# Vision-transformer layer on eight cores: the first batch's second normalisation split between ScalarE and VectorE

**Trace summary.** How to read it: one execution, slowest core, us unless ns; L and a number is a source line. 1 busy time by engine, 2 the same in 40 slices (tenths; PEclk the granted TensorE clock), 3 DMA queues, 4 the chain that set the end, 5 groups by cost and what they waited for, 6 DMA issues and landing times.

```text
span 110.9 us, 1645 instructions; the slowest of 8 cores (109.5 to 110.9 us)
## 1 busy us (share of the span) xinstructions
PE 97.2 (88%) x508; PEld 51.0 (46%) x508; DVE 71.3 (64%) x238; ACT 39.7 (36%) x99; POOL 51.8 (47%) x54
## 2 busy tenths in 40 slices
PE   6795098897798999999999999999999999989920
PEld 6694097796544534443324433333523232237810
DVE  0588910599789797999934988534727554345282
ACT  0153051221298630402595020640531761340380
POOL 2223073000060899999530193367714678922250
PEclk9999656999999999999999999999999999999999
DMA  2999700000000000000000000000000002000002
GB/s 50 275 277 275 146 3 0 6 0 0 0 0 0 0 0 0 0 6 3 0 3 0 0 0 0 9 0 0 0 0 0 0 0 93 1 0 0 6 0 98
DMA packets 1915, 3.47 MB, mean 31 GB/s; under 512 B 369, under 2 KB 1138, under 8 KB 1778
## 3 DMA queue, kind: packets, MB, share of 16 engines
q1 hardware_dynamic: 1330, 2.79, 8.6%
q10 hardware_dynamic: 576, 0.57, 2.5%
HBM read 2.84 MB, written 0.52 MB: 30 GB/s over the span
## 4 chain that ended last, share of the span: by engine, by line
PE 69%; DMA 12%; DVE 11%; ACT 2%; issue 2%; POOL 2%; DVEq 0%
PE hid L1078 26%; PE py L1093 15%; PE m L1093 11%; DMA fixed_sb<-in_fixed 9%; DMA xin<-in_patches 3%; PE m L1129 2%; PE m L1042 2%; PE py L989 2%; PE py L959 2%; POOL egap L363 2%; DVE xn L727 2%; DVE h L698 1%; PE m L1054 1%; DVE halves L705 1%; PE hid L980 1%
## 5 line engine op out<-in xcount | busy, mean ns | idle before, releaser
L801 DVE SCALAR_TENSOR_TENSOR hg<-hid,nb,gt 128x512 f32<-128x512 f32 x35 | 25.4, 746 | 19.3 <-PE hid L1078 9.1
L1078 PE MATMUL hid<-xs,w1f 64*128 64x512 f32 x128 | 34.6, 622 | 0.0
L381 POOL TENSOR_TENSOR hg<-rl,gt 128x512 f32<-128x512 f32 x21 | 27.3, 1314 | 14.6 <-ACT rl L499 11.2
L499 ACT ACTIVATE rl<-hid,per_row_sb 128x512 f32<-128x512 f32 x21 | 14.4, 687 | 28.6 <-PE hid L1078 28.3
L1078 PEld LDWEIGHTS hid<-xs,w1f 64*128 64x128 f32 x128 | 11.8, 185 | 18.2 <-issue 11.4
L1093 PE MATMUL py<-hg,w2f 128*64 128x512 f32 (+1 forms) x80 | 17.4, 560 | 0.0
L1093 PE MATMUL m<-hg,w2f 128*64 128x512 f32 (+1 forms) x80 | 13.9, 473 | 0.0
L363 POOL TENSOR_TENSOR egap<-fixed_sb,gap 128x8 f32<-128x8 f32 x2 | 3.3, 1652 | 20.1 <-DVE gap L745 20.1
L1093 PEld LDWEIGHTS py<-hg,w2f 128*64 128x64 f32 x80 | 5.0, 136 | 9.0 <-issue 6.4
L1093 PEld LDWEIGHTS m<-hg,w2f 128*64 128x64 f32 x80 | 4.7, 136 | 7.6 <-issue 7.2
L795 DVE SCALAR_TENSOR_TENSOR hg<-hg,nb,gt 128x512 f32<-128x512 f32 x5 | 6.8, 1397 | 0.0
(11 more groups left out here) (147 smaller groups left out, 124.2 us busy)
## 6 DMA issues: line engine op xcount, KB each, us to landing
w1f<-in_w SPq DMA_DIRECT2D x1, 1024.0 KB, 10.7
w2f<-in_w SPq DMA_DIRECT2D x1, 512.0 KB, 6.9
xin<-in_patches ACTq DMA_DIRECT2D x1, 256.0 KB, 3.2
pos_in_sb<-in_pos SPq DMA_DIRECT2D x1, 256.0 KB, 3.6
xin<-in_patches SPq DMA_DIRECT2D x1, 256.0 KB, 4.8
out<-res SPq DMA_DIRECT2D x1, 256.0 KB, 2.0
out<-res SPq DMA_DIRECT2D x2, 128.0 KB, 1.8
fixed_sb<-in_fixed ACTq DMA_DIRECT2D x1, 204.0 KB, 10.1
```

What stands on the lines that cost most here:

```text
L381: nc.gpsimd.tensor_tensor(hg[g % HRING][:, :], relued(g)[:, :], gt[k][n][:, :], ALU.mult).then_inc(gated_pool, 1)
L499: nc.scalar.activation(relued(g)[:, :], hid[g % GROUP][:, :], ACT.Relu, bias=b1s[:, c:c + 1]).then_inc(relu_done, 1)
L801: nc.vector.scalar_tensor_tensor(hg[g % HRING][:, :], hid[g % GROUP][:, :], nb1[:, c:c + 1], gt[k][n][:, :], ALU.max, ALU.mult).then_inc(g ...
L1078: nc.tensor.matmul(hid[(g + n) % GROUP][:, :], w1f[rows, pair_of(c)], xs[k][rows, :], start=True, stop=True).then_inc(s_done, 1)
```

**Starting point.**

| | before |
|---|---|
| time, median of 3 runs | 114.13 us (113.41 to 114.49) |
| the profiled execution's own time | 112.73 us |
| its span on the slowest core (core 2) | 110.9 us |
| spans of all cores | 109.5 to 110.9 us |
| busy: TensorE / VectorE / GpSimd / ScalarE | 97.2 / 71.3 / 51.8 / 39.7 us |
| 16 to 24 us: TensorE / VectorE / ScalarE busy | 7.21 / 3.29 / 1.94 us |
| 24 to 30 us: TensorE / VectorE / ScalarE busy | 4.70 / 5.14 / 1.12 us |

**Reference program.**

```python
h = tok_ref(x, W, b, pos_embed)                 # patches @ W.T + b + positions, (16, 1024, 64)
h = h + attn_ref(layernorm(h), ...)             # attention without softmax, 8 heads
h = h + ffn_ref(layernorm(h), ...)              # 16 experts, the best 2 of each token
...
def layernorm(x):
    m, v = mean(x), var(x)                      # over the 64 channels
    return (x - m) / sqrt(v + 1e-5)
...
def ffn_ref(x, ...):
    top, idx = top_k(x @ gate_w + gate_b, 2)
    w = softmax(top)
    out = relu(x @ w1 + b1) @ w2 + b2           # for every expert
    y = x + sum(w * out[idx])
    return layernorm(y) * gamma + beta
```

**Patch.** For the first batch, the first four blocks are normalised by ScalarE in the form `rstd*h + shift`; VectorE computes the shift of these four blocks, and still normalises the last four. On ScalarE the four blocks stand between the square root of the first half and that of the second; on VectorE the first half's reciprocal and shift stand ahead of the second half's statistics. A semaphore of its own tells TensorE that the first half is there.

```diff
-            def normalise_again():
+            def normalise_again(k, halves_here):
 
-                act.wait_ge(rstd2_ready, 4)
-                act.wait_ge(shift2_ready, 1)
-                for t in range(T):
-                    last = nc.scalar.activation(xn[1][:, block_of(t)], h2[1][:, block_of(t)], ACT.Identity,
-                                                bias=shift2[1][:, t:t + 1], scale=rstd2[1][:, t:t + 1])
+                act.wait_ge(rstd2_ready, (1, 4)[k])
+                act.wait_ge(shift2_ready, k + 1)
+                for t in range(halves_here * T // 2):
+                    last = nc.scalar.activation(xn[k][:, block_of(t)], h2[k][:, block_of(t)], ACT.Identity,
+                                                bias=shift2[k][:, t:t + 1], scale=rstd2[k][:, t:t + 1])
                     if t % (T // 2) == T // 2 - 1:
-                        last.then_inc(xn_ready, 1)
+                        last.then_inc(xn_ready if k == 1 else first_xn_ready, 1)
...
             root_again(0, 0)
+            normalise_again(0, 1)
             root_again(0, 1)
             roots(1)
             copy_x(0, 0)
...
-            def shift_again():
-                dve.wait_ge(rstd2_ready, 4)
-                nc.vector.scalar_tensor_tensor(shift2[1][:, :], stats2[1][:, :, 0], -1.0, rstd2[1][:, :],
+            def shift_again(k):
+
+                its = its_blocks(0) if k == 0 else slice(0, T)
+                dve.wait_ge(rstd2_ready, (1, 4)[k])
+                nc.vector.scalar_tensor_tensor(shift2[k][:, its], stats2[k][:, its, 0], -1.0, rstd2[k][:, its],
                                                ALU.mult, ALU.mult).then_inc(shift2_ready, 1)
 
-            def normalise_again(half):
-                dve.wait_ge(rstd2_ready, half + 1)
-                for t in range(half * T // 2, (half + 1) * T // 2):
+            def normalise_half():
+                dve.wait_ge(rstd2_ready, 2)
+                for t in range(T // 2, T):
...
             add_attention(0, 1)
+            invert_again(0, 0)
+            shift_again(0)
             statistics_of_halves(0, 1)
-            invert_again(0, 0)
             statistics(0, 1)
-            normalise_again(0)
             invert_again(0, 1)
-            normalise_again(1)
+            normalise_half()
             sum_squares(1, 1)
...
-                pe.wait_ge(xn_ready, 2 * k + half + 1)
+                if (k, half) == (0, 0):
+                    pe.wait_ge(first_xn_ready, 1)
+                else:
+                    pe.wait_ge(xn_ready, 2 * k + half)
```

More of the change, by code:

```diff
@@ L192, in tower @@
         rstd2_ready, shift2_ready, xn_ready = sem("rstd2_ready"), sem("shift2_ready"), sem("xn_ready")
+        first_xn_ready = sem("first_xn_ready")
         x_turned, x_ready = sem("x_turned"), sem("x_ready")
@@ L556, in _ @@
                 if g == 25:
-                    normalise_again()
+                    normalise_again(1, 2)
                 if g == 27:
@@ L892, in _ @@
                     invert_again(1, 1)
-                    shift_again()
+                    shift_again(1)
                 if g == 28:
```

**Forecast.** Where the change acts, one chain mostly on VectorE was taken to bound the kernel. Taking 0.7 us off it was outweighed by waiting for the second square root, summing to +0.3 us: 114.4 us, range 113.5 to 115.1.

**Effect.** Run time went up by 1.2%.

The kernel became slower: the median of 26 executions each went from 114.02 to 115.06 us. The ratio is 1.012, with a 95% interval of 1.0065 to 1.0176. It is taken over the undisturbed executions only, and as some of these still have single cores at 1.2 GHz until 25 us or later, the medians of all executions and the lengths of the stages are given beside ratios from here on.

What follows compares the result with a forecast made beforehand.

Steps and rivals of the forecast that it cites:

- VectorE's chain: Before the gate matmuls: statistics, two normalisations, second batch's sums, ScalarE's copy bind; gains or losses reach the end almost undiminished.
- four blocks on ScalarE take 1.4 us: First batch's first half: eight such blocks take ScalarE 2.76 us, so four take about 1.4 us, ending at about 25.7.
- VectorE idles before the second half: First batch: VectorE waits some 0.6 us for the second square root, issued on ScalarE behind the four blocks.
- The sum of this step, +0.3 us: Second half's normalisation in the first batch starts at about 26.2 instead of 25.92 us, so +0.3 us.
- nothing is won at the first transposes: First batch: the first transposes still start near 25.8 us, so no gain there.
- no change that counts: Whole kernel: +0.3 us, 0.3% of the time; chance 0.84 for within 1%.
- a lower TensorE clock through longer idle time: Between transposes and gate matmuls: one 2.8 us slice does half its work, about 116.0 us; slower by over 1%: chance 0.11.

**Why the prediction missed.**

The main cause of the measured slowdown of 1.04 us is that the change shifts the later instructions to other places in two engines' programs: five more instructions on ScalarE, three fewer on VectorE. One later activation of ScalarE then starts 0.31 us late, which lengthens the way between the two batches' gate matmuls from 31.87 to 32.18 us, and an 8 KB instruction transfer moves from ahead of the last output into it, with which the end grows from 5.11 to 5.48 us. Shifting the two programs alone, with the old order of work, took the kernel from 114.10 to 115.06 us. The change with five idle instructions more, which give VectorE's later instructions their old place and move ScalarE's two further on, took 114.20 us. Their ratios to the kernel before, 1.004 (0.997 to 1.010) and 1.010 (1.001 to 1.018), do not tell the two apart. The stages do, on all eight cores, and so do mean spans of cores with a mean granted clock of 0.974 to 0.986: 110.87 +- 0.17 and 110.23 +- 0.11 us, against 109.97 +- 0.10 us before.

- The prediction had VectorE's chain bound the stage up to the gate matmuls, with TensorE only filling time. That was right on cores at full clock: 0.2 us of the chain arrived at the gate matmuls as 0.20 us. On cores at 1.2 GHz until 25 to 27 us it was not: there TensorE's own fillers end last (its first transposes start without any idle time), and they need 9.0 to 9.2 us from attention to gate with and without the change. Such a core, by its mean clock, is the slowest in 18 of 28 executions after the change.
- That four blocks on ScalarE take 1.4 us, that the second square root has to stand behind them and that VectorE idles before the second half was right: 1.43 us, and 0.82 us of idleness where 0.6 us were forecast. The sum of this step, +0.3 us, came out at +0.20 us. The Trainium skill, "ScalarE: Activation LUTs", section "What ACT_TABLE_LOAD costs", gives an activation 186 ns + 0.833 ns for each element, about 93 ns for each per-partition operand, and an overlap of 93 ns back to back; an estimate by it is 0.425 us for such a block and 0.33 us from start to start. The trace agrees, with 0.426 us for one of the second batch's blocks and 0.33 us from start to start.
- That nothing is won at the first transposes was nearly right: they start 5.27 us after the attention's matmuls instead of 5.38 us, and as they are not last it brings nothing.
- The step that failed is the last: that +0.3 us of the chain is the whole sum, "no change that counts". It took everything behind the gate matmuls to follow unchanged. The runs show two further terms there, 0.32 us and 0.37 us, together more than twice the sum forecast. They go with the count of instructions ahead: both appeared where the counts were shifted without the change, and both went where the counts were altered with the change in place, on all eight cores each time. That 115.06 us still falls below the 115.1 us at which the range ended is luck: the range was wide enough for terms that were not in the sum.
- The way to a slower end that was named, a lower TensorE clock through longer idle time, was not it. (Its price was also off: it counted four slices of 0.5 to 0.6 in the clock of the page before, which shows three, and 1.4 us, half of a slice of 2.8 us, on top of 114.13 us and its own 0.3 us makes 115.8 us, not 116.0.) Where the clock fell, it fell before 16 us, ahead of the first changed instruction, was full again by 27 us and stayed so to beyond 106 us, in both traces; and cores with the long low stretch, by a mean clock under 0.9385, are about as frequent before (51 of 304) as after (44 of 224).

What is shown and what is argued: that the place in the program decides both terms is shown by adding and taking away instructions alone. How the place does it is open. Counted in the trace from zero, the late activation is ScalarE's instruction 59 in every kernel that has the delay; it is instruction 54 in the kernel before and 61 where idle activations were added to the change, and there instruction 59 is a block in the midst of the eight or the activation ahead of the wait. An instruction refill at that place would fit: in the kernels with the delay an 8 KB instruction transfer starts 1.0 to 1.3 us after the wait ahead of instruction 59 is passed (at 55.56 us on core 1 after the change), and where two idle activations are added to the change it comes 1.7 us earlier, at 53.84 us. But the late activation does not wait for this transfer, which starts 0.6 to 0.9 us after it (55.56 against 54.88 us on core 1). And in the kernel before, without the delay, the transfer also starts 1.1 to 1.5 us after the same wait, on core 1 0.2 us ahead of instruction 59 (55.86 against 56.06 us). The Trainium skill, "Runtime: NRT & Kernel Launch", section "Instruction fetch mechanics", says that an engine's instruction memory is refilled in 16 KiB blocks by a DMA queue of the sequencer's own, and that crossing a block boundary is "mostly hidden". This case shows 8 KB transfers beside 16 KB ones; if the two terms are such crossings, they were not hidden.

At the end, the two last stores are issued 2.12 and 2.99 us behind the last matmul in every kernel, to 0.01 us, so neither VectorE nor SyncE is late there: the time is lost between issue and landing. With the 8 KB transfer among the stores' packets the last packet ends the later the longer that transfer takes, after the change from 4.48 us behind the last matmul where it took 0.54 us to 4.84 us where it took 0.77 us. Two cores with the shifted programs and the old order of work do not follow this: there it started at 3.5 and 3.6 us instead of 3.1 us behind the last matmul, took 0.31 us, and the last packet ended at 4.87 and 5.00 us. With the transfer ahead of the bulk of the packets the last one ends at 4.33 to 4.38 us on every core of every kernel. That the transfer and the stores hold each other up because they use one DMA engine is argued, not shown.

Nor do the terms account for all: on the cores at 1.2 GHz, which are mostly the slowest, they give 0.32 + 0.37 = 0.7 us, and the medians differ by 0.9 to 1.0 us. The rest of 0.2 to 0.3 us is no larger than the scatter between the three medians of the kernel before (114.02, 114.10 and 114.38 us), and stays open.

**What to carry to other kernels.**

When a change adds or removes a few instructions on an engine, compare the stages behind it one by one, from landmark to landmark on cores of the same clock, and look at the gaps called issue right behind a wait and at instruction transfers among the last stores; a fraction of a microsecond there can belong to the place in the program and not to the idea, as it did here. Before such a change is dropped, pad the engine's program with a few idle instructions where it has time, and measure again: here two activations and three memsets took back 0.8 of 0.9 us. They need not restore the old place: of the three places that ScalarE's late activation had in these kernels (54, 59 and 61), only 59 had the delay. Work moved to an idle engine ahead of a short operation that the chain needs from that engine delays the chain: here the second square root stood behind the four blocks and VectorE idled for 0.82 us. No run put it elsewhere.

**What the runs showed of the hardware that was not expected.**

- A delay of 0.31 us in ScalarE's issue (0.36 us from the end of the wait to the activation against 0.05 us), the same to 0.01 us on all eight cores, that appears and disappears with the number of instructions ahead of it.
- When a single 8 KB instruction transfer of 0.3 to 0.8 us falls among the last stores' packets, the last packet of the output ends 0.1 to 0.7 us later, though the stores are issued at the same time.
- The mean span of cores of the same kernel on the same chip differs by 2.3 us (109.97 against 112.26 us) between a mean granted clock of 0.974 to 0.986 and one of 0.930 to 0.938, so that the median of the slowest of eight cores hides differences of 0.3 us that the stages of a single trace show.
